# Storing the rows to be transposed graph by graph instead of node by node

## What was changed

The buffers sum_even and sum_odd are declared as [feature, graph, node] instead of [feature, node, graph]. The transposes read one graph's 128 nodes side by side instead of every eighth element. VectorE's three kinds of writes into the buffers run over the same elements in the same order as before, nodes outside and the 8 graphs inside, so that neighbours in its order of writing are 128 elements (512 bytes) apart instead of adjacent. Its inputs are as they were.

```diff
-        sum_even = at("sum_even", [P, P, CB], F32, AT_Z2 + 24 * KIB)
-        sum_odd = [at(f"sum_odd{k}", [P, P, CB], F32, offset)
+        sum_even = at("sum_even", [P, CB, P], F32, AT_Z2 + 24 * KIB)
+        sum_odd = [at(f"sum_odd{k}", [P, CB, P], F32, offset)
...
-                                        (sum_even, sum_odd[c % 3])[t][:, :, half * GB + b], ident[:, :])
+                                        (sum_even, sum_odd[c % 3])[t][:, half * GB + b, :], ident[:, :])
...
-                    odd = sum_odd[c % 3][:, 1:P:2, :]
+                    odd = sum_odd[c % 3][:, :, 1:P:2].rearrange("p b t -> p t b")
...
-                    dve.tensor_tensor(sum_even[:, :, :], hi[:, 0:N:2, :], lo[:, 0:N:2, :],
+                    dve.tensor_tensor(sum_even[:, :, :].rearrange("p b t -> p t b"), hi[:, 0:N:2, :], lo[:, 0:N:2, :],
...
-                    dve.tensor_tensor(sum_odd[c % 3][:, 0:P:2, :], hi[:, 1:N:4, :], lo[:, 1:N:4, :],
+                    dve.tensor_tensor(sum_odd[c % 3][:, :, 0:P:2].rearrange("p b t -> p t b"), hi[:, 1:N:4, :], lo[:, 1:N:4, :],
```

## The program it belongs to

```python
h = relu(einsum('ts,bsh->bth', adj, x @ Wg0 + bg0))
h = relu(einsum('ts,bsh->bth', adj, h @ Wg1 + bg1))
for p in range(1, MAX_SKIP + 1):            # 1..4
    nw = Tv // p
    wins = h[:, :nw * p, :].reshape(Bv * nw, p, Hd)
    last = _lstm_last(Wih[p - 1], Whh[p - 1], bih[p - 1], bhh[p - 1], wins)
    idx = jnp.arange(nw) * p + (p - 1)
    h = h.at[:, idx, :].set(last.reshape(Bv, nw, Hd))
...
x = x + h
```

## Baseline

| | |
|---|---|
| median of 3 runs | 490.83 us (490.78 to 492.32) |
| profiled execution, its time | 492.32 us |
| profiled execution, its span | 490.5 us |
| PE busy | 441.1 us (90%), 2401 instructions |
| PEld busy | 375.7 us (77%) |
| DVE busy | 363.0 us (74%), 690 instructions |
| ACT busy | 296.3 us (60%) |
| chain that ended last | PE 68%, DVE 16%, POOL 6%, ACT 6% |

### One profiled run, no edit

How to read it: one execution, slowest core, us unless ns; L and a number is a source line. 1 busy time by engine, 2 the same in 40 slices (tenths; PEclk the granted TensorE clock), 3 DMA queues, 4 the chain that set the end, 5 groups by cost and what they waited for, 6 DMA issues and landing times.

```text
span 490.5 us, 6860 instructions
## 1 busy us (share of the span) xinstructions
PE 441.1 (90%) x2401; PEld 375.7 (77%) x2401; DVE 363.0 (74%) x690; ACT 296.3 (60%) x469; POOL 94.1 (19%) x224
## 2 busy tenths in 40 slices
PE   2499998985599999999989999999999999999993
PEld 1477873435599998988878888899999888877763
DVE  6888877788285857544999978687778877757664
ACT  1467758814637364537998876676766646454452
POOL 3999400003554546300000000000000000000000
PEclk9999998997699999999999999999999999999998
DMA  8900000000000000000000000000000010102102
GB/s 272 276 1 0 0 0 2 0 0 0 1 0 1 1 0 2 1 0 1 1 1 0 1 1 0 2 0 1 1 0 23 22 44 0 44 21 64 44 22 64
DMA packets 17289, 11.25 MB, mean 23 GB/s; under 512 B 575, under 2 KB 17134, under 8 KB 17262
## 3 DMA queue, kind: packets, MB, share of 16 engines
q1 hardware_dynamic: 17180, 10.88, 7.6%
q10 hardware_dynamic: 82, 0.02, 0.0%
HBM read 6.71 MB, written 4.19 MB: 22 GB/s over the span
## 4 chain that ended last, share of the span: by engine, by line
PE 68%; DVE 16%; POOL 6%; ACT 6%; issue 2%; DMA 1%; ACTq 0%; DVEq 0%; POOLq 0%
PE ps L397 18%; PE ps L399 18%; PE ps L398 18%; PE ps L477 6%; ACT gate L764 3%; DVE gate L1042 2%; POOL lnt L352 2%; PE ps L535 2%; PE ps L537 2%; PE ps L536 2%; POOL normed L365 1%; PE ps L488 1%; DVE x_row L1089 1%; DVE gate L1116 1%; DVE st L900 1%
## 5 line engine op out<-in xcount | busy, mean ns | idle before, releaser
L764 ACT ACTIVATE gate<-ps,lbias 128x512 f32<-128x512 f32 (+2 forms) x252 | 147.6, 657 | 78.4 <-PE ps L399 71.1
L397 PE MATMUL ps<-h_hi,wl_hi 128*128 128x512 f32 (+2 forms) x252 | 94.8, 376 | 3.9 <-DVE x_row L1089 2.1
L398 PE MATMUL ps<-h_lo,wl_hi 128*128 128x512 f32 (+2 forms) x252 | 93.1, 369 | 0.0
L399 PE MATMUL ps<-h_hi,wl_lo 128*128 128x512 f32 (+2 forms) x252 | 93.0, 369 | 0.0
L1116 DVE TENSOR_TENSOR gate<-gate 128x512 f32<-128x512 f32 (+2 forms) x36 | 22.0, 612 | 53.2 <-ACT gate L764 53.2
L397 PEld LDWEIGHTS ps<-h_hi,wl_hi 128*128 128x128 f32 x252 | 47.7, 189 | 13.5 <-issue 4.4
L397 PE MATMUL ps<-mid_hi,wl_hi 128*128 128x512 f32 (+2 forms) x144 | 51.9, 361 | 1.3 <-DVE mid_lo L1062 1.3
L399 PEld LDWEIGHTS ps<-h_hi,wl_lo 128*128 128x128 f32 x252 | 47.7, 189 | 7.1
L398 PEld LDWEIGHTS ps<-h_lo,wl_hi 128*128 128x128 f32 x252 | 47.6, 189 | 6.2
L399 PE MATMUL ps<-mid_hi,wl_lo 128*128 128x512 f32 (+2 forms) x144 | 51.6, 358 | 0.0
L398 PE MATMUL ps<-mid_lo,wl_hi 128*128 128x512 f32 (+2 forms) x144 | 51.5, 358 | 0.0
(11 more groups left out here) (160 smaller groups left out, 954.7 us busy)
## 6 DMA issues: line engine op xcount, KB each, us to landing
out_dram<-x_row SPq DMA_DIRECT2D x16, 256.0 KB, 2.3
x_row<-in_x_dram SPq DMA_DIRECT2D x3, 1024.0 KB, 11.2
x_row<-in_x_dram SPq DMA_DIRECT2D x2, 512.0 KB, 4.9
raw_l<-in_L_gnn_Wih_dram SPq DMA_DIRECT2D x4, 256.0 KB, 6.2
raw_l<-in_L_gnn_Whh_dram SPq DMA_DIRECT2D x3, 256.0 KB, 5.0
raw_a<-in_adj_dram SPq DMA_DIRECT2D x1, 256.0 KB, 2.8
raw<-in_L_gnn_W_dram SPq DMA_DIRECT2D x2, 128.0 KB, 7.3
raw_g<-in_L_gnn_Wg_dram SPq DMA_DIRECT2D x2, 64.0 KB, 6.3
```

Of the source, the lines that this page charges most:

```text
L397: pe.matmul(dst, w_hi, m_hi, start=start, stop=False, skip_group_check=True)
L398: pe.matmul(dst, w_hi, m_lo, start=False, stop=False, skip_group_check=True)
L399: return pe.matmul(dst, w_lo, m_hi, start=False, stop=stop, skip_group_check=True)
L764: act.activation(gate[:, u % SLOTS, f, 0:cols], ps[:, 4 * (u % 2) + f, 0:cols], ACT.Tanh if f == 2 else ACT.Sigmoid, bias=lbias[:, col:col ...
```

## A guess before measuring

In the last 120 us TensorE and VectorE were taken to alternate in setting the pace. Shorter transposes take 1.2 us off and the writes cost nothing: 490.8 - 1.2 = 489.6 us, range 487.9 to 493.0.

## Measured

Slower: a run takes 0.51% more time than it did.

The changed kernel takes 493.17 us (median of 6 runs, 492.25 to 493.95), the kernel before beside it 491.3 us (490.78 to 492.86). The ratio is 1.0051, with an interval of 1.0028 to 1.0075: slower by about half a per cent, or 2.5 us. The two medians are only 1.9 us apart; the ratio takes in all 24 executions of the changed kernel, 492.02 to 495.72 us with a mean of 494.09 us, against a mean of 491.56 us before. The profiled executions have spans of 492.3 us (changed) and 490.5 us (before).

What follows compares the result with a forecast made beforehand.

Steps and rivals of the forecast that it cites:

- the way to the other side: Wide output stride halves the twelve additions' pace: VectorE +10 us, about 4 on the chain, near 493.8 us; chance slower 0.24.
- The wide output step: VectorE's twelve writes of the sums, neighbours 512 bytes apart, were taken to cost nothing: one element per cycle in any order.
- Contiguous stationary operands load faster: In the 64 transposes of the sums, the stationary operand would load in 140 ns against 190.
- Each transpose would then occupy TensorE for 29 to 42 ns less: Over the 64 transposes of the sums, about 2.3 us less on TensorE, some 1.2 us off the end.
- The last four transposes: One TensorE stretch of 0.70 us at the very end, of which 0.15 us should go.

## Afterwards

### Why the prediction was wrong

The main cause of the measured outcome is VectorE's writes with 512 bytes between neighbours. They raised its twelve operations on the sums from 1.22 and 0.69 us to 2.02 and 1.04 to 1.09 us, 6.3 us in all, of which 2.8 us reached the last transposes. With these writes alone, and the transposes reading every eighth element as before, the kernel took 494.0 us against 490.72 us, a ratio of 1.0067 (1.0044 to 1.009). With the contiguous reads of the transposes alone, and VectorE writing adjacent elements as before, it took 491.14 us against the same 490.72 us, a ratio of 1.0013 (0.9995 to 1.0031). From the start of the first addition into sum_even to the end, called the tail below, the traces give 119.75 us before, 119.8 with only the contiguous reads, 123.0 with only the scattered writes and 122.95 with both.

I forecast 489.6 us, with a range of 487.9 to 493.0 us; measured were 493.17 us, 0.17 us outside it and on the other side of no change; the mean of all 24 executions was 494.09 us. The range ended below 493.8 us, the time that I gave to the way to the other side myself. Point by point:

- *The wide output step was taken to cost nothing, since one element leaves the engine per cycle in any order.* This is the step that failed, and it turned the sign. The evidence for it was operations that read PSUM with wide steps and keep 1.2 ns an element (1,220 ns for 1,024 elements with 1 KB between neighbours in PSUM); I carried it over from PSUM reads to SBUF writes, for which I had no row. In operations of 128 elements and more, the SBUF operands that are not contiguous in the trace before have 8 bytes between neighbours, or come in runs of 4 or 8 adjacent elements, and those do run at full pace. Written with 16, 32, 64 or 256 bytes between neighbours, 1,024 elements took 2.05, 2.21, 1.96 and 2.03 us against 1.22 side by side. With the inputs read 64 bytes apart and the output written contiguously they took 2.01 us. So 1 KB between neighbours was free in PSUM reads, and 16 bytes were not free in SBUF writes.
- *The way to the other side: the pace of the twelve writes halves, 10 us more for VectorE, 4 us of it on the chain, 493.8 us.* The mechanism was right, and this is what happened, though the pace did not quite halve: the term was too large by a factor of 1.6 (6.3 us instead of 10). The share of it on the path was nearly right, 2.78 of 6.3 us by the start of the last transposes (44%) where I had 4 of 10. That 493.8 us came so close to the measured time is partly luck: 0.42 us of the tail's 3.2 came from TensorE's clock, which I had not reckoned with. The forecast's own terms also add up to 489.6 + 4 = 493.6 us and not 493.8.
- *Contiguous stationary operands load faster, 140 ns instead of 190.* Right: the loads of the even pieces took 140 ns.
- *Each transpose would then occupy TensorE for 29 to 42 ns less, 2.3 us in all, 1.2 us of it off the end.* Wrong: the matmuls of the even pieces took 4.8 us before and after. The two averages that I compared, 121 and 150 ns, came from blocks of different length. The timeline of the kernel before shows it (start us, us, engine, line, count):

```profile
73.05 1.91 PE L462 MATMUL ps<-ident,raw_l 128*128 128x128 f32 x16
...
374.12 0.60 PE L592 MATMUL ps<-ident,sum_even 128*128 128x128 f32 x4
```

  One matmul lasts 0.273 us, and in a block the next one starts before it ends. So the distance between two starts is (1.91 - 0.273) / 15 = 0.109 us for the transposes with contiguous operands, and (0.60 - 0.273) / 3 = 0.109 us for those with elements 32 bytes apart. The part of the last matmul that nothing overlaps is spread over 16 in one case and over 4 in the other. The slower weight load was hidden already in such a block.
- *The last four transposes, 0.70 us, would save 0.15 us.* The chain's last stretch held four, but eight were transposed there, in two groups. Started from rest they do show the faster load: 0.64 us for four and 1.27 us for eight with only the contiguous reads, against 0.70 and 1.33, and the tail was no shorter (119.8 against 119.75 us).

Not in the forecast was TensorE's clock at the end. Before, the last eight transposes ran at full clock in 1.33 us; after, the granted clock had fallen to 0.50 (1.2 GHz) while TensorE waited for VectorE's last product into sum_odd, and they took 1.94 us. With that last write alone put on adjacent addresses and the rest of the change kept, the tail was 122.3 us, 0.35 us of the gain from the write and about 0.3 us from transposes of which the first still met the full clock. The loss does not need the fall: with the changed layout written graph by graph, nodes inside, the clock held and the eight took 1.27 us. The tail was still 494.0 - 370.96 = 123.0 us, as the last eight already started 3.31 us late there, against 2.78 us in the changed kernel, behind sums into sum_odd that took 1.21 us instead of 1.09.

### What to carry to other kernels

When a layout is changed to suit the reader, price the writer too: on VectorE, an addition of 1,024 elements with 16 bytes or more between neighbours of an SBUF operand cost about 1.98 instead of 1.19 ns an element, and from 16 bytes on the distance hardly mattered, while 8 bytes cost nothing. A faster weight load gains nothing where the spacing between matmuls is set by something else (0.109 us here, with loads of 140 ns as with 190); read that spacing from two blocks of known length in the timeline, never from busy time divided by a count. Split the tail by the delay at each landmark: of twelve operations that got slower, five cost almost nothing, and those with another engine waiting right behind them passed three quarters or more of it on.

### What the runs showed of the hardware

- VectorE's two-operand f32 operation on 1,024 elements: 1.22 us with a contiguous output and inputs in runs of 8 adjacent elements, 2.0 to 2.2 us with 16 to 512 bytes between the neighbours of the output, and 2.01 us with 64 bytes between those of both inputs. With both sides spread, 512 elements took 1.21 us (inputs 128 bytes, output 8 bytes apart) and 1.08 us (32 and 8 bytes), against 0.69 us.
- Free in the kernel before: 8 bytes between the neighbours of the output and of one input (284 and 289 ns for 128 elements, where adjacent ones would take 287 by an estimate from 686 ns for 512 and 1,218 ns for 1,024), and runs of 4 elements, one starting every 32 bytes, with 1 KB between neighbours of the PSUM input (1,220 ns for 1,024).
- A 128x128 f32 weight load takes 140 ns contiguous and 190 ns with 32 bytes between elements. Neither shows in the 0.109 us between the starts of two transposes in a block; four transposes that TensorE starts from rest take 0.64 us with the one and 0.70 us with the other.
- TensorE's granted clock fell from 1.00 to 0.50 in or after a wait of 2.5 to 2.9 us near the end. It fell ahead of the last eight transposes in the changed kernel and with only the scattered writes, among them with the last write alone on adjacent addresses, and only when they were done in the kernel before, with only the contiguous reads, and with the layout written graph by graph. Those eight took 1.94 us at the lower clock and 1.27 to 1.33 us at the full one.
